# Output projection into the heads' bank in a layer's last slots, loads split by order of need, and the norm floor on GpSimd

### What does this kernel compute?

```python
def _layer(x, wqkv, qs, ksc, wo, lg, lb, w1, b1, w2, b2):
    h = shift_token(x)
    q, k, v = jnp.split(h @ wqkv, 3, axis=-1)          # 8 heads of 64
    q = l2norm(q) * qs                                 # t / clip(norm(t), 1e-12)
    k = l2norm(k) * ksc
    q, k = rotary_xpos(q, k)
    o = local_attention(q, k, v)                       # windows of 64 and the one before
    x = x + o @ wo
    h = layernorm(shift_token(x)) * lg + lb
    a, g = jnp.split(h @ w1 + b1, 2, axis=-1)
    return x + (a * gelu(g)) @ w2 + b2
...
x = x + 0.5 * _L0_ffn_ref(_layernorm(x), ...)          # layers 0 and 1
x = x + _L0_attn_ref(_layernorm(x), ...)               # global, per sequence
x = x + 0.5 * _L0_ffn_ref(_layernorm(x), ...)          # layers 2 and 3
```

### What was edited?

In slots NT-4 to NT-1, TensorE runs a different order, and ScalarE computes the first half of the exponentials ahead of the copy of the transposed heads. For the last six tiles of a layer the output projection goes to bank 5, and no longer waits for exponentials. The last tile's values go to bank 1. The floor of the squared norms moves from VectorE to GpSimd. The two halves of a rotated sine product are one instruction. The first loads are split and reordered, the rotary tables are first built for two row blocks alone, and the mask's conversion moves to slot -2. In the first MLP group but one, a wait for the last residual moves from chunk 0 to chunk 1.

```diff
+        def out_bank(t):
+            return 5 if t.row >= NT - 6 else 3
...
-            load_rows(0)
+            sp.dma_start(X[:, 0:2, :], x_rows[0][:, 0:2, :]).then_inc(first_rows, 16)
             sp.dma_start(ident[:], id_in).then_inc(ident_in, 16)
-            sp.dma_start(rot[:], rot_in.rearrange("t (m p) d -> p t m d", p=P)).then_inc(consts_in, 16)
+            load_qk(0)
             load_scales(0)
-            load_projections(0)
+            load_rotary(0, 2, first_rot)
+            sp.dma_start(X[:, 2:MT, :], x_rows[0][:, 2:MT, :]).then_inc(loaded[0], 16)
+            load_v(0)
+            load_rotary(2, MT, other_rot)
+            sp.dma_start(mask32, masks_in.rearrange("t p c -> p t c")).then_inc(mask_in, 16)
+            load_wo(0)
             load_rows(1)
-            sp.dma_start(mask32, mask_in.rearrange("t p c -> p t c")).then_inc(consts_in, 16)
...
             def root(t):
-                wait(pool, floor_ready, before(t, 0))
+                wait(pool, ssq_ready, before(t, 0))
+                wait(pool, rnorm_ready, before(t, 1))
+                nc.gpsimd.tensor_scalar(ssq_floor[:], ssq[:], 1e-24, None, ALU.max).then_inc(floor_ready, 1)
+                pool.wait_ge(floor_ready, t.n + 1)
                 wait(pool, qkr_ready, before(t, 1))
...
             def local_slot(L, s):
                 if s <= 0 and (t := tile_at(L, s + 4)):
                     tokens(t)
-                if t := tile_at(L, s - 2):
+                tail = s >= NT - 4
+                if s == NT:
+                    gated(group_at(L, 0), 0)
+                if not tail and (t := tile_at(L, s - 2)):
+                    outputs(t)
+                if t := tile_at(L, s):
+                    exponents(t, 0)
+                if tail and (t := tile_at(L, s - 2)):
                     outputs(t)
...
-                for e in range(2):
-                    lo = e * (DH // 2)
-                    nc.vector.tensor_tensor(
-                        y[:, :, e, :], x[:, :, 1 - e, :],
-                        sin[:, t.m, i:i + 1, lo:lo + DH // 2].to_broadcast([P, HEADS, DH // 2]),
-                        ALU.mult).then_inc(rot_ready, 1)
+                part = sin[:, t.m, i, :].rearrange("p (e d) -> p e d", e=2)
+                nc.vector.tensor_tensor(y, x[:, :, ::-1, :],
+                                        part.unsqueeze(1).to_broadcast([P, HEADS, 2, DH // 2]),
+                                        ALU.mult).then_inc(rot_ready, 1)
...
                 sin_part(t, 1)
-                wait(dve, ssq_ready, before(t, 0))
-                wait(dve, rnorm_ready, before(t, 1))
-                nc.vector.tensor_scalar_max(ssq_floor[:], ssq[:], 1e-24).then_inc(floor_ready, 1)
...
+                if L == 0 and s == -3:
+                    dve.wait_ge(other_rot, 64)
+                    tables(0, 2, MT)
+                if L == 0 and s == -2:
+                    dve.wait_ge(mask_in, 16)
+                    nc.vector.tensor_copy(mask[:], mask32).then_inc(consts_done, 1)
...
-            dve.wait_ge(consts_in, 32)
-            tables(0)
-            nc.vector.tensor_copy(mask[:], mask32).then_inc(consts_done, 1)
+            dve.wait_ge(first_rot, 64)
+            tables(0, 0, 2)
...
             def project_out(t):
 
                 wait(pe, oT_ready, before(t, 0))
-                if u := tile_at(t.L, t.row + 2):
-                    pe.wait_ge(probs_ready, 2 * u.n + 1)
-                else:
-                    wait(pe, x1_ready, before(t, 1))
+                if t.row == 0:
+                    pe.wait_ge(wo_in, 16 * (t.L + 1))
+                if out_bank(t) == 3:
+                    pe.wait_ge(probs_ready, 2 * tile_at(t.L, t.row + 2).n + 1)
...
+                elif NT - 4 <= s < NT:
+                    scores(tile(0))
+                    weigh_values(tile(-1))
+                    heads_transpose(tile(-2))
+                    if t := tile(3):
+                        project_v(t)
+                    weights_transpose(tile(0), 0)
+                    project_out(tile(-2))
+                    weights_transpose(tile(0), 1)
+                    if t := tile(2):
+                        keys_transpose(t)
+                        queries_transpose(t)
```

More of the change, by code:

```diff
@@ L94, in before, with macaron @@
     return times * (t.n + 1 - k)
-def macaron(nc, x_in, wq_in, bq_in, wk_in, bk_in, wv_in, bv_in, wo_att_in, bo_in,
-            wqkv_in, qs_in, ks_in, wo_in, lng_in, lnb_in, w1_in, b1_in, w2_in, b2_in,
-            rot_in, mask_in, id_in, out):
+def macaron(nc, x_in, wq_in, bq_in, wk_in, bk_in, wv_att_in, bv_in, wo_att_in, bo_in,
+            wqkv_in, qs_in, ks_in, wout_in, lng_in, lnb_in, w1_in, b1_in, w2_in, b2_in,
+            rot_in, masks_in, id_in, out):
     B, N, D = x_in.shape
@@ L108, in macaron @@
     out_rows = out.rearrange("b (m p) d -> b p m d", p=P)
+    rot_rows = rot_in.rearrange("t (m p) d -> p t m d", p=P)
     with ExitStack() as ctx:
@@ L289, in v_bank @@
         def v_bank(t):
-            return 0 if t.L and t.row < 3 else 5
+            return 0 if t.L and t.row < 3 else 1 if t.row == NT - 1 else 5
+        def out_bank(t):
+            return 5 if t.row >= NT - 6 else 3
         def qT_bank(t):
             return 1 if t.L and t.row < 2 else 5
+        FIRST_UNITS = (range(0, 1), range(1, 2), range(2, 4), range(4, 6))
         def norm_units(L, s):
@@ L311, in load_rows, with load_rotary @@
                 sp.dma_start(X[:, b * MT:(b + 1) * MT, :], x_rows[b]).then_inc(loaded[b], 16)
+            def load_rotary(lo, hi, done):
+                for t in range(4):
+                    sp.dma_start(rot[:, t, lo:hi, :], rot_rows[:, t, lo:hi, :]).then_inc(done, 16)
             def load_scales(L):
                 i = L % DEPTH
-                wait(sp, tables_ready, 4 * L)
+                wait(sp, tables_ready, 4 * L + 4 if L else 0)
                 sp.dma_start(qks[:, 0, :], qs_in[i:i + 1, :].partition_broadcast(P)).then_inc(scales_in, 16)
@@ L321, in load_projections, with load_qk, load_v, load_wo @@
                 wait(sp, v_psum, NT * L)
-                sp.dma_start(wqkv[:], wqkv_in[i]).then_inc(wa_in, 16)
+                load_qk(i)
+                load_v(i)
                 wait(sp, attn_ready, NT * L)
-                sp.dma_start(wo[:], wo_in[i].rearrange("(c p) n -> p c n", p=P)).then_inc(wa_in, 16)
+                load_wo(i)
+            def load_qk(i):
+                sp.dma_start(wqkv[:, 0:2 * INNER], wqkv_in[i][:, 0:2 * INNER]).then_inc(wqk_in, 16)
+            def load_v(i):
+                sp.dma_start(wqkv[:, 2 * INNER:3 * INNER], wqkv_in[i][:, 2 * INNER:3 * INNER]).then_inc(wv_in, 16)
+            def load_wo(i):
+                sp.dma_start(wo[:], wout_in[i].rearrange("(c p) n -> p c n", p=P)).then_inc(wo_in, 16)
             def load_gates(L):
@@ L359, in load_global @@
                 sp.wait_ge(pv_ready, NT * DEPTH)
-                for i, t in enumerate((wq_in, wk_in, wv_in, wo_att_in)):
+                for i, t in enumerate((wq_in, wk_in, wv_att_in, wo_att_in)):
                     sp.dma_start(w_att[:, i, :], t).then_inc(w_in, 16)
@@ L422, in total @@
             def total(t):
-                wait(pool, rot_ready, before(t, 0, 6))
+                wait(pool, rot_ready, before(t, 0, 4))
                 both = qk_cos[:, t.m % 2, :]
@@ L481, in _ @@
             pool.wait_ge(consts_done, 2)
-            for lo in (0, 2, 4):
-                normalise(lo, range(lo, lo + 2))
+            for rows in FIRST_UNITS:
+                normalise(rows[0], rows)
             program(local_slot, mlp_slot, global_slot)
@@ L567, in local_slot @@
                     normal(group_at(L, 1))
-                if t := tile_at(L, s):
-                    exponents(t, 0)
                 if t := tile_at(L, s + 4):
@@ L667, in _, with tables @@
         def _(dve):
-            def tables(L):
+            def tables(L, first=0, end=MT):
+                ms, n = slice(first, end), end - first
                 dve.wait_ge(scales_in, 32 * (L + 1))
                 for t in range(2):
-                    nc.vector.tensor_tensor(cos[:, :, t, :], rot[:, t], qks[:, t:t + 1, :].to_broadcast([P, MT, DH]),
+                    nc.vector.tensor_tensor(cos[:, ms, t, :], rot[:, t, ms], qks[:, t:t + 1, :].to_broadcast([P, n, DH]),
                                             ALU.mult).then_inc(tables_ready, 1)
@@ L677, in tables @@
                         ins = nc.vector.tensor_tensor(
-                            sin[:, :, t, lo:lo + DH // 2], rot[:, 2 + t, :, lo:lo + DH // 2],
-                            qks[:, t:t + 1, other:other + DH // 2].to_broadcast([P, MT, DH // 2]), ALU.mult)
+                            sin[:, ms, t, lo:lo + DH // 2], rot[:, 2 + t, ms, lo:lo + DH // 2],
+                            qks[:, t:t + 1, other:other + DH // 2].to_broadcast([P, n, DH // 2]), ALU.mult)
                         if e == 1:
@@ L748, in queries @@
                 wait(dve, qkr_ready, before(t, 2))
```

(71 more changed lines are left out.)

5 lines of the change are left out of this document (2 added, 3 removed).

### What does the profiler show before the change?

The page is one execution under the profiler, slowest core; times in us unless marked ns, Lnnn a source line. Parts: engine busy times, 40 slices in busy tenths (PEclk is TensorE's granted clock), DMA queues, the critical chain, the costliest instruction groups (busy, mean ns, idle before and its releaser), DMA issues.

```text
span 3128.7 us, 84476 instructions
## 1 busy us (share of the span) xinstructions
PE 3019.2 (97%) x31009; PEld 2182.5 (70%) x31009; DVE 2676.7 (86%) x6052; ACT 2224.1 (71%) x5488; POOL 1676.7 (54%) x1000
## 2 busy tenths in 40 slices
PE   6999999999999999989999699999999999999999
PEld 3777777666777777656777477777766677777766
DVE  6999999678888888768999599999966888888865
ACT  4888888436888887328889388888853688888832
POOL 6888886115666665541000588888621466666610
PEclk9999999999999999999999899999999999999999
DMA  4111112101111111100000011111211111111211
GB/s 117 33 35 34 33 38 51 45 20 31 33 36 33 36 43 42 46 8 1 1 1 1 18 35 35 34 33 40 45 47 22 31 33 36 33 36 40 46 39 51
DMA packets 136855, 107.23 MB, mean 34 GB/s; under 512 B 80937, under 2 KB 102402, under 8 KB 136450
## 3 DMA queue, kind: packets, MB, share of 16 engines
q1 hardware_dynamic: 136450, 101.83, 14.4%
HBM read 12.67 MB, written 4.19 MB: 5 GB/s over the span
## 4 chain that ended last, share of the span: by engine, by line
PE 88%; DVE 8%; issue 2%; ACT 2%; DMA 0%; SPq 0%; DVEq 0%; ACTq 0%
PE psum L1171 13%; PE psum L1045 10%; PE psum L1148 7%; PE psum L1184 7%; PE psum L1195 7%; PE psum L1215 6%; PE psum L1102 6%; PE psum L1071 5%; PE psum L1136 4%; PE psum L1416 3%; PE psum L1229 3%; PE psum L1242 3%; PE psum L1392 3%; PE psum L1092 3%; PE psum L1402 2%
## 5 line engine op out<-in xcount | busy, mean ns | idle before, releaser
L420 POOL TENSOR_TENSOR rnorm<-ssq_floor,neg_half 128x16 f32<-128x16 f32 x256 | 746.7, 2917 | 659.8 <-DVE qkr L741 626.4
L495 ACT ACTIVATE shared<-psum,neg_max 128x128 f32<-128x128 f32 x2048 | 594.3, 397 | 24.5 <-DVE neg_max L717 24.5
L425 POOL TENSOR_TENSOR qk_cos<-qk_cos,qk_sin 128x1024 f32<-128x1024 f32 x256 | 607.8, 2374 | 0.0
L1171 PE MATMUL psum<-wqkv,hT 128*128 128x512 f32 x1024 | 533.9, 605 | 21.6 <-DVE qk_sin L702 9.7
L702 DVE TENSOR_TENSOR qk_sin<-psum,sin 128x256 f32<-128x256 f32 x1024 | 382.0, 414 | 90.9 <-ACT sq L502 89.9
L516 ACT COPY shared<-psum 128x512 f32<-128x512 f32 x256 | 150.0, 586 | 358.5 <-PE psum L1136 358.5
L708 DVE TENSOR_TENSOR qk_cos<-psum,cos 128x512 f32<-128x512 f32 x512 | 348.7, 682 | 55.1 <-ACT sq L502 54.9
L554 ACT ACTIVATE shared<-psum,b1g 128x512 f32<-128x512 f32 (+1 forms) x192 | 131.3, 686 | 351.7 <-PE psum L1045 349.6
L1195 PEld LDWEIGHTS psum<-wo,shared 128*128 128x128 f32 x2048 | 267.0, 192 | 139.5 <-issue 139.2
L502 ACT ACTIVATE sq<-psum 128x512 f32<-128x512 f32 x512 | 335.0, 654 | 30.9 <-PE psum L1171 30.9
L1045 PE MATMUL psum<-shared,w1g 128*128 128x512 f32 (+1 forms) x768 | 345.8, 593 | 7.2 <-DVE shared L807 5.3
(11 more groups left out here) (131 smaller groups left out, 6580.2 us busy)
## 6 DMA issues: line engine op xcount, KB each, us to landing
vprev<-v SPq DMA_DIRECT2D x512, 130.0 KB, 2.3
shared<-Y SPq DMA_DIRECT2D x32, 256.0 KB
shared<-Y SPq DMA_DIRECT2D x32, 254.0 KB
X<-in_L_attn_x SPq DMA_DIRECT2D x8, 512.0 KB, 6.9
out<-X SPq DMA_DIRECT2D x8, 512.0 KB, 3.6
wqkv<-in_L_ffn_wqkv SPq DMA_DIRECT2D x4, 768.0 KB, 4.5
w<-in_L_ffn_w SPq DMA_DIRECT2D x4, 341.0 KB
wo<-in_L_ffn_wo SPq DMA_DIRECT2D x4, 256.0 KB, 4.8
```

The costliest lines, as they stand in the source:

```text
L420: nc.gpsimd.tensor_tensor(rnorm[:], ssq_floor[:], neg_half[:], ALU.pow).then_inc(rnorm_ready, 1)
L425: nc.gpsimd.tensor_tensor(both, both, qk_sin[:, t.m % 2, :], ALU.add).then_inc(sum_ready, 1)
L495: last = nc.scalar.activation(probs[:, c * P:(c + 1) * P], bank(3 + i, (c % 4) * P, (c % 4 + 1) * P), ACT.Exp, bias=neg_max[:, c:c + 1])
L1171: nc.tensor.matmul(bank(i), hT[:, t.m * P:(t.m + 1) * P], wqkv[:, i * INNER:(i + 1) * INNER], start=True, stop=True).then_inc(qk_psum, 1)
```

### What were the times without the change?

| what | value |
|---|---|
| time, median of 3 runs | 3134.05 us (3133.75 to 3137.78) |
| the profiled execution | 3130.48 us, span 3128.7 us |
| PE busy | 3019.2 us, 97% |
| DVE busy | 2676.7 us, 86% |
| ACT busy | 2224.1 us, 71% |
| POOL busy | 1676.7 us, 54% |
| chain that ended last | PE 88%, DVE 8%, issue 2%, ACT 2% |
| norm floor on DVE (L765) | 256 times, mean 549 ns |

### What happened to the run time?

Faster: a run takes 1.2% less time than it did.

| | median of its runs | range |
|---|---|---|
| before | 3134.6 us (4 runs) | 3133.75 to 3137.78 |
| changed | 3095.95 us (4 runs) | 3094.52 to 3099.33 |

The ratio is 0.9876, with a 95% interval of 0.9859 to 0.9894: the change makes the kernel faster by 1.2%. That is 38.65 us between the medians, and 3128.7 - 3092.7 = 36.0 us between the spans of the two profiles.

The account below looks back on a forecast made before the run. The prediction took TensorE to bound the body of a layer, leaving only its idle time at the edges to win. Sum: 3134 - 14 (last slots) - 7 (start) = 3113 us, range 3103 to 3124.

Parts of the forecast that it names:

- the mechanism: Layer's last slots: the output projection waits for exponentials, 5.4 us per layer, while ScalarE copies the transposed heads before computing them.
- 3.5 us per layer: Layer's last slots: gain counted after part comes back as waits for the exponentials' second half; 14 us in all.
- The first part: Layer's last slots: exponentials' first half ahead of the copy fills idle time, shortening the chain about 1.1 us per slot.
- The quarter given back: Layer's last slots: part of 1.1 us in each of four slots returns as waits for the second half, leaving 3.5 us.
- the time of the first rotated product: Start: put at about 15 us instead of 21.91 us, with scales and first rotary rows ahead; 7 us earlier.
- the tables waited for the mask: Start: VectorE sits for 10.15 us until 18.75 us because the rotary tables wait for the mask.
- Nothing from the body: Body of a layer: no gain expected, since TensorE sets the time and neither VectorE nor GpSimd does.
- The way to the other side that the prediction gave: Body: floor on GpSimd makes it or the rotated tile the limit; 0.12 us in each of 256 slots gives about 3144 us.

### Why was the prediction right in direction and too small?

The prediction was a gain of 14 us in the last slots of the four layers, 7 us at the start and nothing elsewhere, 21 us in all. The spans of the two profiles differ by 36.0 us: 19.9 us in the last slots, 1.7 us of clock behind one of them, 10.3 us at the start, and 4.1 us in the bodies of the layers (3.1 us of it in the first eight tiles of layers 1 to 3).

**The main cause is the order of work in a layer's last slots**, and the mechanism was named rightly: TensorE has too little work there, the chain of scores, maxima, exponentials, weight transposes and weighing sets the slot, and ScalarE waited for the transposed heads ahead of exponentials that could have run. With all of the last slots put back the kernel took 3120.31 us, against 3095.95 us for the full change; by the two traces the last slots lost 4.97 us in each layer, 19.9 us, and 5.8 us more came in the two stretches (from tile 62 of layers 1 and 2 to the next layer) in which the clock fell more often. From the norms of tile 62 in layer 0 to those of tile 0 in layer 1, the kernels took:

| | TensorE's order and banks as before | TensorE's order and banks changed |
|---|---|---|
| heads' copy first | 148.05 us | 147.31 us |
| exponentials first | 144.99 us | 143.08 us |

ScalarE's order alone gives 3.06 us, TensorE's alone (with the order of the two slots that follow) 0.74 us, both 4.97 us: 1.17 us more than the two apart. The second pays more with the first: a projection moved behind weight transposes saves little while these wait for late exponentials (24.1 us over 16 waits with only the heads' copy put first), and exponentials that come early are held up by a projection that waits for the copy (9.6 us over 12 waits, 0.8 us each). The bank that the projection writes is not part of it: with the projection kept in its old bank the same stretch took 142.89 us and the kernel 3094.96 us.

**The step that failed there is the size: 3.5 us per layer.** It took 1.1 us off each of four slots and then gave back a quarter, for waits on the second half of the exponentials. The first part was right: from one slot's first exponential to the next it took 7.57, 7.57 and 7.13 us in layer 0 before, and 6.38, 6.50 and 6.04 us changed. The quarter given back is what was wrong. Few of those waits came: the waits for exponentials fell from 21.7 us to 1.5 us at the projection, and 3.9 us appeared at the weight transposes. TensorE's idle time in the 100 us that hold the end of layer 0's slots fell from 6.98 to 2.09 us. Those 4.97 us per layer against 3.5 us are 5.9 us over four layers.

**The clock was left out.** In the kernel before, TensorE's granted clock was at 1.2 in place of 2.4 GHz for 3.41 us from 2291.6 us on, right behind an idle piece of 1.81 us in layer 2's last slots, and that stretch gained 1.7 us more than the others. With the last slots put back, the trace has four such intervals, at 1228, 1245, 1361 and 2283 us, all but the third within a layer's last slots. It is not certain to happen: with only the heads' copy put first, TensorE idles nearly as much (6.86 us from 500 to 600 us, against 6.98 us before) and there is none of these four. Why it comes in one run and not in the other stays open. At the start it went against the change: up to tile 8 of layer 0 the clock was at its lower level for 17.1 us in the changed kernel and for 6.8 us before; what that cost isn't shown.

**At the start, the time of the first rotated product was put too late**, at 15 us; it came at 11.83 us. That the tables waited for the mask, which landed at 18.7 us, was right. The step that failed is what bounds them once that wait is gone. In the kernel before, the scales landed at 12.8 us, behind the whole rotary load of 1 MB, which landed at 10.2 us; with 2.55 us for the tables that gives 15.3 us, near the forecast's 15 us, though the forecast doesn't say what its figure is made of. SyncE's timeline in the kernel before:

```profile
2.01 0.90 SPq L401 DMA_DIRECT2D rot<-rotary  x1
2.96 4.73 SPq L316 DMA_DIRECT2D qks<-in_L_ffn_q_scale  x1
7.73 0.43 SPq L317 DMA_DIRECT2D qks<-in_L_ffn_k_scale  x1
```

And in the changed kernel, where the scales go out ahead of the rotary rows:

```profile
2.20 0.43 SPq L326 DMA_DIRECT2D qks<-in_L_ffn_q_scale  x1
2.67 0.43 SPq L327 DMA_DIRECT2D qks<-in_L_ffn_k_scale  x1
3.14 1.97 SPq L321 DMA_DIRECT2D rot<-rotary  x4
```

There the scales landed at 6.6 us and the first quarter of the rotary rows at 7.3 us, and VectorE took the tables at 10.60 us, after the statistics of token rows that it had waited for until 9.15 us. The same small load took 4.73 us to issue behind the 1 MB rotary load and 0.43 us ahead of it; that this issue time held anything back isn't shown, since the DMA engines were busy for 92% of 2 to 10 us meanwhile. With loads, tables and mask put back in the old order, the kernel took 3108.85 us and was 8.7 us later at tile 8. The rest of the start's 10.3 us may be the floor's: with it back on VectorE, tile 8 is 2.0 us later, but five traces with one and the same start differ there by 1.25 us.

**"Nothing from the body" was wrong, by 4.1 us, and the step is that TensorE's full row in one middle stretch of layer 0 was read as proof that no other engine sets a slot anywhere in the body.** The floor is the lower bound of 1e-24 under the squared norms. In the middle of layers 0 and 2, VectorE was busy for 99.6 of 100 us before, and a slot took 8.31 us; in layers 1 and 3 VectorE was at 89 of 100 us, and a slot took 8.29 us. With the floor on GpSimd the slots of layer 2 took 8.29 us throughout, and with it back on VectorE 8.31 us again: VectorE was the limit there. This is the smaller part: from tile 8 to 62 it gave 0.84 us in layer 2 and 0.29 us in layer 0, no more than traces of one body differ there, and nothing in layers 1 and 3. Most of VectorE's extra time was the floor, an operation on 128x16 values. VectorE in the kernel before, in layer 0:

```profile
302.30 1.02 DVE L765 TENSOR_SCALAR ssq_floor<-ssq 128x16 f32<-128x16 f32 x1
```

and GpSimd beside it:

```profile
300.91 2.38 POOL L425 TENSOR_TENSOR qk_cos<-qk_cos,qk_sin 128x1024 f32<-128x1024 f32 x1
303.25 0.24 POOL L437 TENSOR_SCALAR ln_rstd<-ln_moments 128x1 f32<-128x1 f32 x1
303.58 0.58 POOL L441 TENSOR_TENSOR ln_rstd<-ln_rstd,neg_half 128x1 f32<-128x1 f32 x1
```

The floor ends when GpSimd's sum ends. It takes 1.01 to 1.03 us in 49 of the 64 slots of layer 0, and 0.17 us in the middle of layers 1 and 3, where the sum is over when the floor starts. In the first slots of layers 1 and 3, though, the two meet again, and here lies the larger part of the 4.1 us. For tiles 4 and 5 of layer 1 the floor took 1.06 and 1.20 us, and from the norms of tile 4 to those of tile 6 it took 16.3 us before, 15.5 us changed, and 16.3 us with the floor back on VectorE. That way the first eight tiles of layers 1 and 3 gained 0.75 us each. Those of layer 2 gained 1.62 us, of which the floor gives back 0.8 us; where the other 0.8 us comes from is open. The Trainium skill, "SBUF — State Buffer", section "SBUF: two separate sides", says that VectorE and GpSimd share a pair of ports as an exclusive lock, so that a VectorE operation in a two-port mode waits until GpSimd's is done; the 1.02 us against 0.17 us agree, if the floor runs in such a mode, which no run here shows by itself. With the floor back on VectorE as the only edit, the kernel took 3101.01 us and its span was 5.7 us longer: 2.0 us at the start, the rest in the first tiles of layers 1 to 3 and in layer 2's body. This is the second cause. What the one-instruction sine product gives was not run by itself; with the floor back on VectorE, the slots of layer 0 take 8.31 us as before, so it shows nothing there: both halves took 0.74 us before and 0.68 us as one, and the floor behind them took 1.14 us in place of 1.02 us, until the same sum ended.

**The way to the other side that the prediction gave, a floor that makes GpSimd the limit, is real but late.** GpSimd's timeline in the changed kernel, one slot of layer 0:

```profile
401.85 0.23 POOL L464 TENSOR_SCALAR ln_rstd<-ln_moments 128x1 f32<-128x1 f32 x1
402.16 1.39 POOL L468 TENSOR_TENSOR ln_rstd<-ln_rstd,neg_half 128x1 f32<-128x1 f32 x1
403.66 0.80 POOL L472 TENSOR_SCALAR Y<-X,ln_moments,ln_rstd 128x128 f32<-128x128 f32 x1
404.54 0.27 POOL L444 TENSOR_SCALAR ssq_floor<-ssq 128x16 f32<-128x16 f32 x1
404.89 2.94 POOL L447 TENSOR_TENSOR rnorm<-ssq_floor,neg_half 128x16 f32<-128x16 f32 x1
407.80 2.35 POOL L452 TENSOR_TENSOR qk_cos<-qk_cos,qk_sin 128x1024 f32<-128x1024 f32 x1
410.23 0.23 POOL L464 TENSOR_SCALAR ln_rstd<-ln_moments 128x1 f32<-128x1 f32 x1
```

There is no wait left in it: 7.98 us of work, and 8.38 us from one slot to the next (410.23 - 401.85). The sum before it ended at 401.8 us, and VectorE, which needs that sum, had idled for 0.97 us until then:

```profile
401.86 1.26 DVE L771 TENSOR_TENSOR qkr<-qk_cos,rnorm 128x1024 f32<-128x1024 f32 x1 [0.97 <-issue]
```

But GpSimd is only 0.09 us slower per slot than TensorE's 8.29 us, and it starts layer 0 with a lead. Up to tile 42 the slots take 8.29 us, and only the last dozen or so with layer-norm work beside them take 8.37 to 8.38 us, about 1.1 us in all, which takes back what the shorter slots before had gained. With the old order of loads GpSimd has less of a lead: slots take 8.39 us from tile 16 on, and the stretch from tile 8 to 62 is 3.0 us longer than in the changed kernel. So here the quicker start also kept the floor's new place cheap.

### What carries over to other kernels?

Where the bounding engine runs out of work at the end of a loop, find the engine whose fixed order holds a ready instruction behind one that is still waiting, and swap those two; a second swap, on the consumer's side, may pay more together with the first (4.97 us here, against 3.06 and 0.74 us apart). An engine at 99 of 100 us can be the limit even when TensorE's row is full: compare slot lengths between stages that differ in that engine's load. Look at the duration of tiny instructions stage by stage, since a mean hides those that stand waiting for another engine (549 ns here, of 0.17 and 1.02 us), and count how many slots a small overload needs before it eats the lead.

### What did the runs show of the hardware that was not expected?

- A floor of 128x16 values on VectorE takes 0.17 us alone, 1.02 us in most slots of layers 0 and 2, and up to 2.08 us at the start, beside GpSimd's 2.38 us sum. On GpSimd it takes 0.26 us.
- It works the other way too. GpSimd's power of 128x1 values takes 0.58 us in nearly every slot of the kernel before, and 1.38 or 1.39 us in 23 of 54 times in layer 0 of the changed kernel (so from 402.16 to 403.55 us), where it starts just after VectorE's product of two SBUF operands (401.86 to 403.12 us). In layer 2 it starts ahead of that product (1901.29 against 1901.62 us) and takes 0.58 us, but the 128x128 scaling behind it takes 1.51 us in place of 0.80 us. That delay of 0.7 to 0.8 us, not the floor's 0.27 us, is most of what filled GpSimd's slot. The Trainium skill, "SBUF — State Buffer", section "SBUF: two separate sides", says of the same lock that it also holds for a VectorE operation with two SBUF inputs against one of GpSimd that reads SBUF, and that the one that starts first has it; the power at 402.16 us and the scaling agree. The product at 1901.62 us doesn't: it started while the power was running and took its usual 1.20 us, so by these rows not every such overlap costs a wait.
- A small load took 4.73 us to issue behind a 1 MB load of 256-byte rows (5.08 us in the kernel with the old order of loads put back), and 0.43 us ahead of it.
- Within a layer's last slots the granted clock fell for intervals of 3.4 us in three of the eight cases (two kernels, four layers each) in which TensorE idled there for 6.98 us, each time within 0.8 us behind an idle piece of 1.81 us. It fell in none of the four cases with 6.9 us of idling (only the heads' copy put first), nor in the other 20 with 4.1 us or less.
